# A fused attention and mixture block: a full step reordered on all engines by half chunks, with the square of row tile 0 on ScalarE

## The chip, the cores and the metric

One core of a Trainium2 chip. The metric is the device time of one execution in microseconds, the median of several runs; lower is better. The kernel is written by hand for each engine with semaphores, and works in fp32 with some fp16 and bf16 operands for matmuls.

## What is computed

The input x is (16, 256, 128): 16 sequences of T = 256 tokens, 128 features. The block is an attention layer with residual, then a mixture of eight experts with residual. Only the attention part is touched by the change:

```python
scores_euclid = einsum('bhtd,bhsd->bhts', q, k) / sqrt(D)          # H = 16 heads, D = 8
inner = -q_hyp[0] * k_hyp[0] + dot(q_hyp[1:], k_hyp[1:])           # per head, q and k lifted to a hyperboloid
mdot = maximum(-inner, 1 + 1e-6)
dist = arccosh(mdot)
scores_hyper = -(dist * dist) / curv_k                             # curv_k per head
scores = (1 - alpha) * scores_euclid + alpha * scores_hyper        # alpha per token and head
attn = softmax(where(causal, scores, -inf)) * spike_mask
y = attn @ v
```

The kernel gets arccosh as the logarithm of a sum of two square roots; so for each score it needs a product, a floor (the maximum), two square roots, their sum, a logarithm, the square of the logarithm times a factor per token and head, the sum with the Euclidean score, the row maximum, an exponential and the product with v.

## The kernel before

**Tiling.** A batch (one sequence) has 2 row tiles of 128 queries and 16 heads. Its scores are cut in six chunks of 128x1024 fp32 (`CHUNKS`): chunks 0 and 1 hold row tile 0 (8 heads each, 128 keys), chunks 2 to 5 row tile 1 (4 heads each, 256 keys). A chunk has two halves of 512 columns. `za` holds the chunks of two batches (by parity), `zb` one batch's second root. PSUM has two `score` buffers of one chunk each, two `tra` buffers of a half chunk each, `bld`, and `yps`, where y and the transposed maxima lie.

**Stages.** Step s works on three batches: s (new), b = s - 1, a = s - 2.
- Batch s: TensorE's `produce` writes the hyperbolic products (HYP) of chunk c into a `score` buffer; VectorE's `floor` (L1741) moves them to `zb`, called F0 to F5 in the prediction; ScalarE takes two square roots (L1450, L1453); `add_roots` adds them, chunks 0 and 1 on GpSimd (L705), 2 to 5 on VectorE (L1781); ScalarE's `log` (L1396) takes the logarithm.
- Batch b: VectorE's `square` (L1763) forms factor x v x v, one instruction per head, since the factor `acb` is a scalar per query and head; TensorE writes the Euclidean products (EUC) with the causal mask (L956, L964) into a `score` buffer; VectorE's `score_of` (L1774) adds them and gives the row maximum, M0 to M5 in the prediction; GpSimd's `split_max` (L691 to L701) splits the maxima into three bf16 terms; TensorE's `turn_max` (L995) transposes them; ScalarE's `evac_max` (L1410) copies them to `mrow`; TensorE's `turn` subtracts the maximum (L1010) and transposes the chunk (L1015) into `tra`, half by half; ScalarE's `exps` (L1403) takes the exponential; TensorE's `attend` (L1037) multiplies with v.
- Batch a: the last chunks' `turn`, `exps`, `attend`; then `feature_y` (ScalarE, L1416), `untangle` (TensorE, L1050), `normalise` (VectorE, L1747 to L1753).
- For batch s + 1 GpSimd builds operands: `upper` (L648) and `lower` (L655), HYP first, then EUC; SyncE transposes each kind with one DMA (L412) into `opd`. For batch s + 2 it forms the vectors. It also copies `acb` (`factors`, L664) and v (`values`, L671).

**What sets the order.** Each engine runs one queue in an order that `step` writes out by hand, and every hand-over is a semaphore. `items` gives the order in which the twelve products of a step use the two `score` buffers; product number pos waits until the user two places earlier is done (L970 on). In the old order these are the six floors, then the six scores. ScalarE's roots need one table set and its logarithms and exponentials another (`natural_log_exp_and_others`), so there are two table loads a step: ahead of L1450 and at L1455. GpSimd's waits on `z_ok` put `lower` and `upper` behind VectorE's `add_roots`. Step 0 has no batch b and a; step 16 (`drain`) runs the last scores beside the output projection. Steps 2 to 15 are full. After step 16 the experts follow; they aren't touched.

## Time and profile before

| what | value |
|---|---|
| time, median of 3 runs | 849.44 us (848.62 to 854.9) |
| the profiled execution | 850.94 us, of which the span of the trace is 848.9 us |
| granted TensorE clock, mean | 0.879 |
| attention steps 1 to 15 | about 92 to 620 us of the span |
| last attention stage and projection | about 620 to 690 us |
| experts | from about 690 us on |

Busy time is what the instructions of an engine occupy; PE is TensorE, DVE is VectorE, ACT is ScalarE, POOL is GpSimd. In a timeline, successive instructions of one engine overlap a little, so the difference of two starts is what an instruction costs in a queue. L12 is line 12 of the kernel.

### The profile page before, as it was taken

Reading aid. Unit: us, or ns where it says so; the run is one execution under the profiler, and the core shown is the slowest. Engines: PE = TensorE matmul, PEld = TensorE weight load, DVE = VectorE, ACT = ScalarE, POOL = GpSimd, SP = SyncE. Lnnn points to the kernel's source line nnn. Section 1 sums busy time; section 2 is a strip of 40 time slices with the busy share of each in tenths; the row PEclk is TensorE's granted clock in tenths of the full one; section 3 lists DMA queues with packets and bytes.
Section 4 is the critical chain, followed back from the end, with each engine's and each line's share of the span. In section 5 each row is a group of like instructions: output and inputs, shape, how many; then the busy total and the mean of one; then the engine's idle time right before and its main releaser. Section 6 shows DMA issues by size and latency. Waiting matters only on the chain. (4 is left out here: it accounts for less than half of the span.)

```text
span 848.9 us, 16957 instructions
## 1 busy us (share of the span) xinstructions
PE 618.5 (73%) x5202; PEld 495.1 (58%) x5202; DVE 737.2 (87%) x2388; ACT 592.4 (70%) x905; POOL 581.0 (68%) x1101
## 2 busy tenths in 40 slices
PE   3771147878788788798897888969799863299960
PEld 1430026656576576576676766757578763299950
DVE  4769999988999999999999999999989876068982
ACT  3769738796978978879789788796855531057762
POOL 5497347868778787777787787875653577217775
PEclk9985559899999999999999999999899865599995
DMA  4022012112021121111321311113300013765610
GB/s 119 1 51 49 0 13 39 26 26 51 17 35 27 26 51 26 27 27 26 51 26 26 51 26 26 27 26 79 101 9 1 2 64 135 243 203 170 201 55 20
DMA packets 86951, 46.20 MB, mean 54 GB/s; under 512 B 69947, under 2 KB 78526, under 8 KB 86864
## 3 DMA queue, kind: packets, MB, share of 16 engines
q1 hardware_dynamic: 84080, 38.72, 20.7%
q0 software_dynamic: 2784, 6.43, 2.1%
q8 instruction: 41, 0.67, 0.3%
q14 instruction: 46, 0.38, 0.2%
HBM read 20.72 MB, written 8.10 MB: 34 GB/s over the span
## 5 line engine op out<-in xcount | busy, mean ns | idle before, releaser
L1763 DVE SCALAR_TENSOR_TENSOR za<-za,acb 128x256 f32<-128x256 f32 (+1 forms) x512 | 200.6, 455 | 1.9 <-POOL acb L664 1.9
L1774 DVE CUSTOM_DVE_ANT_0 za<-score,za 128x256 f32<-128x256 f32 (+1 forms) x512 | 148.1, 351 | 2.4 <-issue 0.7
L956 PE MATMUL score<-opd 32*128 32x256 f16 (+1 forms) x1024 | 79.7, 254 | 87.5 <-DVE zb L1741 76.8
L1037 PE MATMUL yps<-pt,vone 128*72 128x128 f32 x1024 | 136.5, 291 | 0.0
L1037 PEld LDWEIGHTS yps<-pt,vone 128*72 128x72 f32 x1024 | 123.7, 154 | 8.6 <-issue 4.2
L1741 DVE TENSOR_SCALAR zb<-score 128x1024 f32<-128x1024 f32 x96 | 113.5, 1213 | 13.3 <-PE score L956 13.2
L1015 PE MATMUL tra<-ident,za 128*128 128x128 f32 x768 | 121.0, 282 | 0.0
L956 PEld LDWEIGHTS score<-opd 32*128 32x128 f16 x1024 | 30.4, 94 | 131.1 <-DVE zb L1741 103.1
L1450 ACT ACTIVATE za<-zb 128x1024 f32<-128x1024 f32 x96 | 100.2, 1043 | 6.5 <-DVE zb L1741 6.4
L1453 ACT ACTIVATE zb<-zb 128x1024 f32<-128x1024 f32 x96 | 101.5, 1057 | 3.0
L1010 PE MATMUL tra<-mrow,pick 128*128 128x256 bf16 (+1 forms) x512 | 76.0, 253 | 36.1 <-ACT pt L1403 16.1
L1396 ACT ACTIVATE za<-za 128x1024 f32<-128x1024 f32 x96 | 101.5, 1062 | 0.0
L705 POOL TENSOR_TENSOR za<-za,zb 128x1024 f32<-128x1024 f32 x32 | 75.2, 2372 | 35.6 <-DVE za L1763 33.7
L1410 ACT ACTIVATE mrow<-yps 12x128 bf16<-12x128 bf16 (+1 forms) x96 | 25.8, 269 | 97.8 <-PE yps L995 97.1
L1015 PEld LDWEIGHTS tra<-ident,za 128*128 128x128 f32 x768 | 90.9, 146 | 1.6
L655 POOL TENSOR_TENSOR stk<-vec,stk 128x256 f16<-128x256 f32 x128 | 86.3, 696 | 1.9
L1781 DVE TENSOR_TENSOR za<-za,zb 128x1024 f32<-128x1024 f32 x64 | 78.5, 1230 | 0.0
L1403 ACT ACTIVATE pt<-tra 128x512 f32<-128x512 f32 x128 | 69.8, 597 | 4.3 <-PE tra L1015 2.9
L1010 PEld LDWEIGHTS tra<-mrow,pick 128*128 128x128 bf16 x512 | 43.4, 101 | 47.5 <-issue 38.7
L648 POOL TENSOR_SCALAR stk<-vec 128x256 f16<-128x256 f32 x128 | 49.8, 416 | 24.4 <-DVE za L1763 23.7
L698 POOL TENSOR_TENSOR mrest<-mrest,mterm 128x4 f32<-128x4 f32 (+1 forms) x96 | 52.6, 548 | 7.7
L691 POOL CAST mterm<-mxs 128x4 bf16<-128x4 f32 (+1 forms) x96 | 23.9, 249 | 42.2 <-DVE mxs L1774 20.4
(267 smaller groups left out, 1334.7 us busy)
## 6 DMA issues: line engine op xcount, KB each, us to landing
za<-in_w SPq DMA_DIRECT2D x39, 256.0 KB, 3.2
za<-rows_d SPq DMA_DIRECT2D x39, 132.0 KB, 2.3
rows_d<-vec SPq DMA_DIRECT2D x9, 132.0 KB
out_x<-zb,za POOLq DMA_INDIRECT x39, 2.5
xin<-in_x SPq DMA_DIRECT2D x1, 512.0 KB, 4.7
opd<-stk SPq DMA_TRANSPOSE x32, 4.3
rows_d<-big,zb POOLq DMA_INDIRECT x32, 2.4
big<-in_wo SPq DMA_DIRECT2D x1, 256.0 KB
```

The source lines that it names most:

```text
L655: last = nc.gpsimd.tensor_tensor(low, given, high, ALU.subtract)
L956: last = nc.tensor.matmul(bank2[:, col:col + width], opd[32 * r:32 * r + 32, par, kind, 0, tt, g, :], opd[32 * r:32 * r + 32, par, kind, 1 ...
L1010: nc.tensor.matmul(tra[j][:, n * width:(n + 1) * width].rearrange("p (t q) -> p t q", q=P), pick[nh][:, head:head + 1].broadcast_to([P, P] ...
L1015: last = nc.tensor.matmul(tra[j][:, n * P:(n + 1) * P], za[:, par, c, j * 512 + n * P:j * 512 + (n + 1) * P], ident[:, :], start=False, st ...
L1037: last = nc.tensor.matmul(yps[0:YW, col:col + P], vflat[:, par, t, first:first + YW], weights_of(b, k)[:, n, :], start=(k == 0 and n == 0) ...
L1396: nc.scalar.activation(za[:, par, c, :], za[:, par, c, :], ACT.Ln).then_inc(l_ok, 1)
L1450: nc.scalar.activation(za[:, par, c, :], zb[:, c, :], ACT.Sqrt, scale=0.5 / (HS * HS)).then_inc(s1_ok, 1)
L1453: nc.scalar.activation(zb[:, c, :], zb[:, c, :], ACT.Sqrt, bias=1.0, scale=0.5 / (HS * HS)).then_inc(s_ok, 1)
L1741: V.tensor_scalar(zb[:, c, :], bank2[:, :], M_MIN * HS * HS, -HS * HS, ALU.max, ALU.add).then_inc(w_ok, 1)
L1763: last = V.scalar_tensor_tensor(v, v, acb[:, par, tt * H + h:tt * H + h + 1], v, ALU.mult, ALU.mult)
L1774: last = V.tensor_tensor_reduce(out=v, in0=bank2[:, col:col + width], in1=v, scale=1.0, scalar=-3.0e38, op0=ALU.add, op1=ALU.max, accum_ou ...
L1781: V.tensor_tensor(za[:, par, c, :], za[:, par, c, :], zb[:, c, :], ALU.add).then_inc(z_ok, 1)
```

## The change

On VectorE, `square` of chunks 0 and 1 is one multiplication of the chunk with `acb` repeated along the keys; the square itself is taken before by ScalarE in place, with a semaphore `ln_ok` between logarithm and square and `q_ok` behind it. All engines' orders of a full step are new: the products follow `MIXED`, floors (0) and scores (1) mixed; TensorE's `turn` and `attend` and ScalarE's `exps` can do one half; GpSimd splits the maxima in other places, copies `acb` earlier and builds the EUC operands behind the last maximum; VectorE's `normalise` is last. `turn_y(0)` waits for the `normalise` of step 15.

```diff
@@ -55,6 +55,7 @@
...
     ZV = NC_ - ZP
+    SQ = 2
     YW = H // 2 * (D + 1)
@@ -306,6 +307,8 @@
...
         l_ok = sem("l_ok")
+        ln_ok = sem("ln_ok")
+        q_ok = sem("q_ok")
         x_ok = sem("x_ok")
@@ -527,11 +530,14 @@
...
+        MIXED = (0, 0, 1, 0, 0, 1, 0, 0, 1, 1, 1, 1)
+
         def items(prev, work):
             if prev and work:
-                return [("floor", c) for c in range(NC_)] + [("mix", c) for c in range(NC_)]
+                kinds = [iter(range(NC_)), iter(range(NC_))]
+                return [(("floor", "mix")[k], next(kinds[k])) for k in MIXED]
             return [("floor" if work else "mix", c) for c in range(NC_)]
@@ -835,37 +841,35 @@
...
                     upper(s + 1, HYP)
+                split_max(b, bpar, 0)
+                factors(s, par, False)
+                pool.wait_ge(x_ok, b * NC_ + 2)
+                add_roots(s, par, 0)
+                if build:
                     lower(s + 1, HYP, 0, 2)
-                if work:
-                    pool.wait_ge(x_ok, b * NC_ + 2)
-                    add_roots(s, par, 0)
-                    add_roots(s, par, 1)
-                split_max(b, bpar, 0)
+                add_roots(s, par, 1)
                 split_max(b, bpar, 1)
+                split_max(b, bpar, 2)
                 if build:
...
                     lower(s + 1, HYP, 2, 4)
-                split_max(b, bpar, 2)
+                split_max(b, bpar, 3)
+                values(s, par, False)
+                split_max(b, bpar, 4)
+                split_max(b, bpar, 5)
                 if build:
...
                     upper(s + 1, EUC)
-                split_max(b, bpar, 3)
                 if build:
...
                     lower(s + 1, EUC, 0, 2)
-                split_max(b, bpar, 4)
                 if build:
...
                     lower(s + 1, EUC, 2, 4)
-                split_max(b, bpar, 5)
-                if work:
-                    factors(s, par, False)
                 if s + 2 < NB:
...
                     vectors(s + 2)
-                if work:
-                    values(s, par, False)
@@ -995,13 +999,13 @@
...
-            def turn(b, par, c):
+            def turn(b, par, c, halves=(0, 1)):
...
                 pe.wait_ge(mr_ok, b * NC_ + c + 1)
-                for j in range(2):
+                for j in halves:
                     k = 2 * c + j
@@ -1017,14 +1021,14 @@
...
-            def attend(b, par, c):
+            def attend(b, par, c, halves=(0, 1)):
...
                     pe.wait_ge(v_ok, 2 * b + 2)
-                for j in range(2):
+                for j in halves:
                     k = 2 * c + j
@@ -1054,7 +1058,7 @@
...
-                pe.wait_ge(y_ok, 2 * n + 2)
+                pe.wait_ge(y_ok, NB - 2 if n == 0 else 2 * n + 2)
                 if n < 3:
@@ -1120,39 +1124,47 @@
...
                     if has_two:
-                        turn(a, par, 5)
                         attend(a, par, 2)
+                        turn(a, par, 5, (0,))
                     prod(4)
                     prod(5)
+                    prod(6)
+                    prod(7)
+                    turn_max(b, bpar, 0)
                     if has_two:
                         attend(a, par, 3)
-                    prod(6)
-                    prod(7)
+                        turn(a, par, 5, (1,))
+                    prod(8)
+                    prod(9)
+                    prod(10)
                     if has_two:
                         attend(a, par, 4)
-                    prod(8)
-                    turn_max(b, bpar, 0)
-                    prod(9)
-                    turn(b, bpar, 0)
                     turn_max(b, bpar, 1)
+                    turn(b, bpar, 0, (0,))
                     if has_two:
-                        attend(a, par, 5)
-                    prod(10)
-                    turn(b, bpar, 1)
+                        attend(a, par, 5, (0,))
+                    turn(b, bpar, 0, (1,))
+                    turn_max(b, bpar, 2)
+                    turn(b, bpar, 1, (0,))
+                    if has_two:
+                        attend(a, par, 5, (1,))
+                    turn(b, bpar, 1, (1,))
+                    turn(b, bpar, 2, (0,))
+                    prod(11)
+                    produce(s + 1, 1 - par, build, True, 0, free=(s, users[-2]))
+                    turn_max(b, bpar, 3)
+                    turn(b, bpar, 2, (1,))
                     if has_two:
                         untangle(a)
-                    turn_max(b, bpar, 2)
                     attend(b, bpar, 0)
-                    turn(b, bpar, 2)
-                    prod(11)
-                    turn_max(b, bpar, 3)
-                    attend(b, bpar, 1)
-                    turn(b, bpar, 3)
-                    produce(s + 1, 1 - par, build, True, 0, free=(s, users[-2]))
+                    turn(b, bpar, 3, (0,))
                     turn_max(b, bpar, 4)
+                    turn(b, bpar, 3, (1,))
+                    produce(s + 1, 1 - par, build, True, 1, free=(s, users[-1]))
+                    attend(b, bpar, 1, (0,))
+                    turn_max(b, bpar, 5)
+                    attend(b, bpar, 1, (1,))
                     turn(b, bpar, 4)
-                    produce(s + 1, 1 - par, build, True, 1, free=(s, users[-1]))
-                    turn_max(b, bpar, 5)
                     return
@@ -1393,10 +1405,16 @@
...
                     act.wait_ge(z_ok, s * ZV + c - ZP + 1)
-                nc.scalar.activation(za[:, par, c, :], za[:, par, c, :], ACT.Ln).then_inc(l_ok, 1)
-
-            def exps(b, c):
-                for j in range(2):
+                v = za[:, par, c, :]
+                nc.scalar.activation(v, v, ACT.Ln).then_inc(ln_ok if c < SQ else l_ok, 1)
+
+            def square(s, par, c):
+                act.wait_ge(ln_ok, s * SQ + c + 1)
+                v = za[:, par, c, :]
+                nc.scalar.activation(v, v, ACT.Square).then_inc(q_ok, 1)
+
+            def exps(b, c, halves=(0, 1)):
+                for j in halves:
                     k = 2 * c + j
@@ -1498,18 +1516,36 @@
...
                     evac_max(s - 1, 0)
-                if has_two:
-                    exps(s - 2, 5)
-                for c in range(NC_):
-                    log(s, par, c)
-                    if has_two and c == 1:
+                    if has_two:
+                        exps(s - 2, 5)
+                    evac_max(s - 1, 1)
+                    log(s, par, 0)
+                    exps(s - 1, 0, (0,))
+                    square(s, par, 0)
+                    evac_max(s - 1, 2)
+                    exps(s - 1, 0, (1,))
+                    exps(s - 1, 1, (0,))
+                    log(s, par, 1)
+                    exps(s - 1, 1, (1,))
+                    if has_two:
                         feature_y(s - 2)
-                    if has_prev and c < 4:
-                        evac_max(s - 1, c + 1)
-                    if has_prev and c < 5:
-                        exps(s - 1, c)
-                if has_prev:
+                    log(s, par, 2)
+                    exps(s - 1, 2, (0,))
+                    evac_max(s - 1, 3)
+                    log(s, par, 3)
+                    exps(s - 1, 2, (1,))
+                    log(s, par, 4)
+                    evac_max(s - 1, 4)
+                    exps(s - 1, 3)
+                    log(s, par, 5)
                     evac_max(s - 1, 5)
+                    square(s, par, 1)
+                    exps(s - 1, 4)
+                else:
+                    for c in range(NC_):
+                        log(s, par, c)
+                        if c < SQ:
+                            square(s, par, c)
@@ -1755,9 +1791,17 @@
...
-                tt = CHUNKS[c][0]
-                dve.wait_ge(l_ok, b * NC_ + c + 1)
+                tt, rows, quads = CHUNKS[c]
                 dve.wait_ge(v_ok, 2 * b + 1)
+                if c < SQ:
+                    dve.wait_ge(q_ok, b * SQ + c + 1)
+                    n, width = len(quads), P * (tt + 1)
+                    v = za[:, par, c, :].rearrange("p (r g w) -> p r g w", r=2, w=width)
+                    a = acb[:, par, tt * H:(tt + 1) * H].rearrange("p (g r) -> p r g", r=4)
+                    a = a[:, rows[0]:rows[0] + 2, quads[0]:quads[0] + n]
+                    V.tensor_tensor(v, v, a.unsqueeze(3).broadcast_to([P, 2, n, width]), ALU.mult).then_inc(x_ok, 1)
+                    return
+                dve.wait_ge(l_ok, b * (NC_ - SQ) + c - SQ + 1)
                 for h, col, width in heads_of(c):
@@ -1977,41 +2021,42 @@
...
                 if has_prev and work:
+                    users = items(has_prev, work)
                     def low(c):
-                        floor(s, c, score[c % 2], True)
+                        floor(s, c, score[users.index(("floor", c)) % 2], True)
                     def top(c):
-                        score_of(b, bpar, c, score[c % 2])
-
+                        score_of(b, bpar, c, score[users.index(("mix", c)) % 2])
+
+                    square(b, bpar, 0)
                     low(0)
                     low(1)
-                    square(b, bpar, 0)
+                    square(b, bpar, 1)
+                    top(0)
                     low(2)
                     low(3)
-                    square(b, bpar, 1)
+                    top(1)
                     low(4)
+                    square(b, bpar, 2)
                     low(5)
...
                         factors_tail(2)
-                    top(0)
-                    top(1)
-                    square(b, bpar, 2)
-                    add_roots(s, par, 2)
                     top(2)
                     square(b, bpar, 3)
+                    square(b, bpar, 4)
+                    add_roots(s, par, 2)
+                    top(3)
+                    top(4)
                     add_roots(s, par, 3)
-                    top(3)
-                    square(b, bpar, 4)
+                    square(b, bpar, 5)
                     add_roots(s, par, 4)
-                    top(4)
-                    square(b, bpar, 5)
+                    top(5)
                     add_roots(s, par, 5)
...
                         normalise(s - 2)
-                    top(5)
                     return
```

## Rows read from the trace of the kernel before

**Rows 1.** Section 1 of the page: busy us, share of the span, instructions.

```profile
PE 618.5 (73%) x5202; PEld 495.1 (58%) x5202; DVE 737.2 (87%) x2388; ACT 592.4 (70%) x905; POOL 581.0 (68%) x1101
```

**Rows 2.** Windows: us, PE, PEld, DVE, ACT, POOL busy (instructions), clock, DMA share, GB/s.

```profile
170.30:206.80 36.50, 29.62 (x273) 23.51 (x272) 32.81 (x110) 29.86 (x42) 26.88 (x57) 0.95 0.16 30
311.40:345.40 34.00, 28.82 (x262) 22.86 (x262) 33.52 (x110) 28.86 (x39) 27.05 (x58) 0.95 0.17 32
```

**Rows 3.** Timeline of VectorE over one step: start us, us, instruction, idle before.

```profile
310.42 0.34 DVE L1747 RECIPROCAL rin<-bld 128x32 f32<-128x32 f32 x1
...
315.46 2.99 DVE L1763 SCALAR_TENSOR_TENSOR za<-za,acb 128x128 f32<-128x128 f32 x8
318.37 2.34 DVE L1741 TENSOR_SCALAR zb<-score 128x1024 f32<-128x1024 f32 x2
320.63 2.59 DVE L1763 SCALAR_TENSOR_TENSOR za<-za,acb 128x128 f32<-128x128 f32 x8
323.15 2.34 DVE L1741 TENSOR_SCALAR zb<-score 128x1024 f32<-128x1024 f32 x2
325.54 0.29 DVE L1774 CUSTOM_DVE_ANT_0 za<-score,za 128x128 f32<-128x128 f32 x1
...
328.92 1.67 DVE L1763 SCALAR_TENSOR_TENSOR za<-za,acb 128x256 f32<-128x256 f32 x4
330.50 1.22 DVE L1781 TENSOR_TENSOR za<-za,zb 128x1024 f32<-128x1024 f32 x1
331.64 0.42 DVE L1774 CUSTOM_DVE_ANT_0 za<-score,za 128x256 f32<-128x256 f32 x1
...
333.01 2.12 DVE L1763 SCALAR_TENSOR_TENSOR za<-za,acb 128x256 f32<-128x256 f32 x4
...
344.49 0.34 DVE L1747 RECIPROCAL rin<-bld 128x32 f32<-128x32 f32 x1
```

**Rows 4.** Timeline of ScalarE over the same step.

```profile
315.97 1.28 ACT L1450 ACT_TABLE_LOAD   x1
...
329.61 1.28 ACT L1455 ACT_TABLE_LOAD   x1
...
333.62 0.27 ACT L1410 ACTIVATE mrow<-yps 24x128 bf16<-24x128 bf16 x1 [0.40 <-PE yps L995]
333.92 1.09 ACT L1403 ACTIVATE pt<-tra 128x512 f32<-128x512 f32 x2
334.88 1.06 ACT L1396 ACTIVATE za<-za 128x1024 f32<-128x1024 f32 x1
335.83 0.59 ACT L1416 ACTIVATE ysb<-yps 72x512 f32<-72x512 f32 x1
```

**Rows 5.** Timeline of ScalarE in the prologue.

```profile
24.96 1.06 ACT L1329 ACTIVATE za<-big 128x1024 f32<-128x1024 f32 x1
26.04 1.28 ACT L1341 ACT_TABLE_LOAD   x1
```

**Rows 6.** Waits from 170 to 619 us: us in total, times, longest.

```profile
ACT mrow L1410 <- PE yps L995: 67.4, 52, 1.8
```

**Rows 7.** Timeline of TensorE over the same step.

```profile
307.61 1.97 PE L1037 MATMUL yps<-pt,vone 128*72 128x128 f32 x16
309.42 0.38 PE L1010 MATMUL tra<-mrow,pick 128*128 128x256 bf16 x2
...
310.07 0.38 PE L1010 MATMUL tra<-mrow,pick 128*128 128x256 bf16 x2
...
326.33 3.46 PE L1037 MATMUL yps<-pt,vone 128*72 128x128 f32 x16
```

**Rows 8.** Timeline of GpSimd: one half of `lower`.

```profile
332.37 1.30 POOL L655 TENSOR_TENSOR stk<-vec,stk 128x256 f16<-128x256 f32 x2
```

**Rows 9.** The tile opd, 300 to 380 us: its transposes.

```profile
DMA to landing us min/median/max: 4.2/4.3/4.3
```

**Rows 10.** Timeline of VectorE at the start of the last stage.

```profile
623.62 5.39 DVE L1763 SCALAR_TENSOR_TENSOR za<-za,acb 128x128 f32<-128x128 f32 x16 [1.91 <-POOL acb L664]
```

## The prediction

> **What bounds the kernel now.** I read the busy shares first: VectorE is busy for 87% of the span [rows 1]. A share is a mean over stages, so next I cut the span into steps. One full step is the distance between two reciprocals of `normalise`: 344.49 - 310.42 = 34.07 us [rows 3]; the fourteen steps with all three batches in flight (s = 2 to 15) run from about 134 to 619.7 us of the span, 34.7 us each on average, of which the plain ones take 34.0 to 34.9. In the window of such a step VectorE is busy 33.52 of 34.00 us, TensorE 28.82, ScalarE 28.86, GpSimd 27.05; in step 3 (170.3 to 206.8) VectorE is idle for 3.7 us and the step is longer [rows 2]. So VectorE's queue is the step. The list of waits shows where there is slack: over 449 us, 13 steps, ScalarE waits 67.4 us, 5.2 per step, for the transposed maxima [rows 6]. ScalarE's idle time costs nothing today, because VectorE sets the pace. It is what the change spends.
>
> **The change, part by part.**
>
> *Square of chunks 0 and 1 on VectorE.* Each was eight SCALAR_TENSOR_TENSOR of 128x128: by starts 318.37 - 315.46 = 2.91 and 323.15 - 320.63 = 2.52 us [rows 3]. Now each is one TENSOR_TENSOR over 128x1024 with one operand repeated. The nearest row is `add_roots`, 331.64 - 330.50 = 1.14 us for the same size [rows 3]. Below I bound it by that; above by what it replaces, 2.7. I take 1.14, since both are plain fp32 two-input operations of 1024 elements. VectorE saves 5.43 - 2.28 = 3.15 us per step. Its floor becomes 34.07 - 0.48 (idle) - 3.15 = 30.4 us.
>
> *Square on ScalarE.* Two ACTIVATE of 128x1024 per step. The same function and size stands in the prologue with 1.06 us [rows 5], as the logarithm of that size has [rows 4]. In a queue such an instruction costs 0.95 us (335.83 - 334.88, [rows 4]). So 1.9 us are added to 28.86 busy: ScalarE's floor becomes 30.8 us, above VectorE's. The bound passes to ScalarE, and the gain cannot exceed 34.07 - 30.8 = 3.3 us a step. Below nothing this cost can't be; its upper end is in the rivals (tables).
> The Trainium skill ("ScalarE: Activation LUTs", rules for kernel authors) says to do multiplications on VectorE and not on ScalarE. By it the squares would stay on VectorE as two more 1.14 us operations and its floor would be 32.7 us; by the rows ScalarE's 0.95 us is no dearer and falls into its idle time.
>
> *The new order.* What the floors allow is only had if nobody waits. I laid one step out, with time 0 at VectorE's first instruction of the step. VectorE: floor (320.63 - 318.37) / 2 = 1.13, score of row tile 0 (328.92 - 325.54) / 2 = 1.69 and of row tile 1 333.01 - 331.64 = 1.37, square of row tile 1 330.50 - 328.92 = 1.6, of which I make 1.7 because GpSimd lengthens some, wide square and `add_roots` 1.14, `normalise` some 0.9; in ScalarE's queue a maximum is 0.30, two exponentials 0.96, a logarithm 0.95; the root stage including its table load is 329.61 - 315.97 = 13.64, so a pair of roots 2.06, and the next load 1.28 [rows 3, 4]. TensorE: `attend` 309.42 - 307.61 = 1.81, I take 1.9, half a `turn` 310.07 - 309.42 = 0.65 [rows 7], a masked product about 0.65, an unmasked one 0.4.
> - VectorE: F0 to 2.3, F1 to 3.4, M0 from 4.5 to 6.2, F2 7.4, F3 8.5, M1 10.3, F4 11.4, F5 14.3, M2 15.7, squares 2 and 3 done at 19.1 with 4, `add_roots` 2 at 20.2, M3 21.6, M4 23.0, `add_roots` 3 at 24.1, M5 28.3, last 30.4. The mixed order of floors (F) and scores (M) puts 1.1 to 1.7 us of other work between a floor and the product that reuses its bank, where in the old order two floors stand alone; a masked product behind one floor (M1) can stall it 0.2 us.
> - ScalarE: the roots of chunk 5 can't begin before F5, so the root stage ends at 16.5 at the earliest, the table is loaded at 17.8. Then maximum 0 to 18.1, exponentials of the old chunk 5 to 19.1, maximum 1, logarithm 0 to 20.3, half 0, square 0 to 21.8, and so on.
> - TensorE must feed this: `turn(b,0)` at 18.5, `attend(a,5)` by halves, `turn(b,1)`, the last products at 24.1, then `produce` of the next step's F0. That one waits for the HYP operands of the next batch: GpSimd's second half of `lower` now stands behind `add_roots` 2 (20.2), takes 1.30, and the DMA transpose lands 4.3 us after its issue [rows 8, 9]: 25.8 against the 24.7 at which TensorE gets there. Behind the waiting `produce` are queued maximum 3, the second half of `turn(b,2)`, `untangle`, `attend(b,0)` (1.9) and `turn(b,3)`. ScalarE therefore gets maximum 4 about 0.9 us late, and the last exponentials, behind `attend(b,1)` and `turn(b,4)`, end at 35.4 instead of 34.0.
> - The ring then closes: 35.4 - 16.5 = 18.9 from the end of the roots to the last exponential, plus the 13.6 of the root stage: 32.5 us. VectorE, with 30.4 of work, waits for the rest at M0 and F3, whose products stand in TensorE's queue behind `turn(b,4)` and `turn(a,5)`.
>
> The ends for this step are 30.8 (no wait anywhere) and 34.7 (every microsecond taken away comes back as a wait). I take 32.5, the hand layout.
>
> *GpSimd.* It gets no new instruction. Its step is 27.05 busy, so 3.8 to 5 us are left. The maxima are split one or two places later behind `add_roots` and `lower`, still 1 us or more before TensorE reads them. EUC operands land in the following step and are needed a step later: nothing. Also at nothing: the new semaphores, the halves of `exps` and `attend` (same instructions), and the wait of `turn_y(0)` for the last `normalise`, once.
>
> *Outside the fourteen steps.* Step 1 has the squares on VectorE too, beside a queue that VectorE fills: -2.3 us. Step 0's two ScalarE squares fall into its 5 us of idle time. In the last stage VectorE waits 1.91 us for the copy of `acb`, then squares 16 times in 5.39 us [rows 10]; the copy is now early and the squares are 2.3. That would be 5 us, but TensorE's chain is dense there; I take 2 (between 0 and 5).
>
> **Sum.** A plain step goes from 34.4 to 32.5: 14 x 1.9 = 26.6; with 2.3 and 2 that is 31 us. The profiled execution took 850.94 us (span 848.9), so 820; the median of the runs lies 1.5 below it: 818.5, rounded to 818.
>
> **Rivals.**
> 1. *All hidden.* The transpose is in time because VectorE runs ahead of ScalarE, and only ScalarE's 30.8 to 31.2 is left. For it: 5.2 us of ScalarE's idle time is of one kind, the maxima [rows 6], and the halves attack just that. Against: all three engines would be over 90% busy in one ring. 14 x 3.4 + 4 = 52 us off: 798.
> 2. *The chain through TensorE takes the gain.* The wait for the transpose, the maximum and `turn` in turn, and `attend` at the lower clock: one `attend` takes 3.46 us where the others take 1.97 [rows 7], after idle time of TensorE; two such in the ring add 3 us to its 30.8. The step is 33.5 to 34.7; less 14 x 0.9 and 4, or none: 833 to 849.
> 3. *Slower: table loads.* If Square isn't in the table set that holds logarithm and exponential, each of the two squares brings a load before and one after it: 4 x 1.28 = 5.1 us on ScalarE per step. Its floor is 30.8 + 5.1 = 35.9, over today's 34.4; with the hand-offs 36.5. 14 x 2.1 = 29, less the 4 outside: 849.4 + 25, about 874. It decides as soon as one square costs more than 1.8 us extra. For it: no row shows Square under that set. Against: the load behind the prologue's Square is that of the next Exp, L1341 [rows 5], so Square shares at least one set with the roots. [...]
> 4. *The repeated operand is no cheaper.* If the wide multiply takes 2.7 us, VectorE's floor is 30.4 + 2 x 1.56 = 33.5: 14 x 0.9 = 13 and 1 to 2 outside, 835.
>
> **Chances.** The layout's case (805 to 830) 0.58; rival 1 0.15; rival 2 with 4 0.21; rival 3 0.06. A change under 1% (8.5 us) can't be told from none here. Faster by over 1% is the first two and most of the third, 0.88; within 1% 0.06; slower 0.06. The range 800 to 837 holds the first case, the upper part of rival 1 and the lower part of rival 2.
>
> **What would show it.** Per step: TENSOR_TENSOR rows of 1.2 us at the square's line, twice; ACTIVATE rows of 1.06 for Square and still two table loads; VectorE idle about 2 us, before scores and floors, released by TensorE; ScalarE over 92% busy, its waits for maxima down from 5.2 to under 2 us; a wait of TensorE at the first product of the next step, ended by the DMA, near 1 us. Four loads or more, a wide multiply over 2 us, or a step of 31 or of 34 us would prove the layout wrong, each at its own place.

## The result and the profile after

The changed kernel takes 876.84 us (median of 4 runs, 874.47 to 877.64), the kernel before beside it 850.78 (848.62 to 854.9): ratio 1.0296 [1.0249, 1.0343], slower by 3%. The forecast was 818, faster by 4%. The profiled execution took 876.14 us with a span of 874.4 and a mean granted clock of 0.839 (before 0.879).

Section 1 of the page, then two windows placed like those of before (columns as in [rows 2]):

```profile
PE 643.5 (74%) x5202; PEld 508.5 (58%) x5202; DVE 747.2 (85%) x2164; ACT 632.0 (72%) x937; POOL 587.8 (67%) x1101
```

```profile
311.40:345.40 34.00, 28.62 (x237) 21.97 (x235) 32.75 (x88) 28.66 (x37) 26.36 (x54) 0.85 0.16 28
348.90:385.40 36.50, 31.54 (x262) 24.17 (x261) 34.97 (x97) 31.34 (x42) 27.16 (x57) 0.86 0.18 31
```

VectorE runs fewer instructions (x88 against x110) and is as busy as before. Busy shares don't say why: something has made its instructions longer. I therefore cut each step at ScalarE's two table loads: the *root stage* runs from the load ahead of the roots to the load behind them, the *exp stage* on to the next step's first. Before, they take 13.64 [rows 4] and, in a plain step of 34.2, 20.6 us. After, they take 17.1 and 19.4 us, the mean of the twelve whole steps behind 177 us of the span: 36.4 us a step. So the loss is all in the root stage, and the exp stage did get shorter. The thirteenth root stage, that of step 15, takes 19.5 us for a reason of its own, shown below; the mean of all thirteen is 17.3.

ScalarE's timeline after, one root stage and the exp stage behind it:

```profile
332.97 1.04 ACT L1468 ACTIVATE za<-zb 128x1024 f32<-128x1024 f32 x1
334.04 1.06 ACT L1471 ACTIVATE zb<-zb 128x1024 f32<-128x1024 f32 x1
338.34 1.06 ACT L1468 ACTIVATE za<-zb 128x1024 f32<-128x1024 f32 x1 [3.24 <-DVE zb L1777]
...
340.50 1.28 ACT L1473 ACT_TABLE_LOAD   x1
...
344.37 0.27 ACT L1428 ACTIVATE mrow<-yps 24x128 bf16<-24x128 bf16 x1 [1.20 <-PE yps L999]
...
346.24 1.05 ACT L1414 ACTIVATE za<-za 128x1024 f32<-128x1024 f32 x1
...
359.82 1.28 ACT L1468 ACT_TABLE_LOAD   x1
```

The roots of chunk 5 wait 3.24 us for F5. VectorE's timeline shows what F5 stood behind:

```profile
329.81 1.22 DVE L1777 TENSOR_SCALAR zb<-score 128x1024 f32<-128x1024 f32 x1
330.95 6.16 DVE L1807 SCALAR_TENSOR_TENSOR za<-za,acb 128x256 f32<-128x256 f32 x4
337.03 1.21 DVE L1777 TENSOR_SCALAR zb<-score 128x1024 f32<-128x1024 f32 x1
...
354.13 1.22 DVE L1802 TENSOR_TENSOR za<-za,acb 128x1024 f32<-128x1024 f32 x1
...
358.80 1.23 DVE L1802 TENSOR_TENSOR za<-za,acb 128x1024 f32<-128x1024 f32 x1 [1.19 <-ACT za L1414]
```

The square of chunk 2, four instructions, takes 6.16 us; in [rows 3] it took 1.67. GpSimd in the same stretch:

```profile
330.36 2.36 POOL L711 TENSOR_TENSOR za<-za,zb 128x1024 f32<-128x1024 f32 x1
332.67 1.67 POOL L661 TENSOR_TENSOR stk<-vec,stk 128x256 f16<-128x256 f32 x2
334.30 2.52 POOL L711 TENSOR_TENSOR za<-za,zb 128x1024 f32<-128x1024 f32 x1
```

Four GpSimd instructions, four of VectorE: each of VectorE's stands until one of GpSimd's is over. The first of the square's four by itself, in a narrower window, ends at 333.00, 0.28 us behind GpSimd's first (332.72):

```profile
330.95 2.05 DVE L1807 SCALAR_TENSOR_TENSOR za<-za,acb 128x256 f32<-128x256 f32 x1
```

In the old order `add_roots` on GpSimd waited for the squares of chunks 0 and 1 and then lay beside floors and scores. The groups of VectorE's square from 170 to 619 us, before (L1763) and after (L1807), say how much it is (busy us, mean ns):

```profile
L1763 DVE SCALAR_TENSOR_TENSOR za<-za,acb 128x256 f32<-128x256 f32 x208 | 94.4, 513 | 0.0
```

```profile
L1807 DVE SCALAR_TENSOR_TENSOR za<-za,acb 128x256 f32<-128x256 f32 x192 | 134.3, 762 | 0.0
```

At 249 ns more each, 16 per step, that is 4.0 us per step: more than the 3.15 that the wide multiply saves. The Trainium skill ("SBUF — State Buffer", Who interferes with whom) says that a VectorE instruction with two SBUF inputs and a GpSimd one that reads SBUF contend for a shared port pair, and that whichever issued first holds it for its whole instruction while the other waits. The trace agrees: over all of it such an instruction of VectorE takes 0.48 us in the median and 2.67 at most (duration in ns, min/median/max):

```profile
L1807 DVE SCALAR_TENSOR_TENSOR za<-za,acb x256: 468/476/2673, 106.7 to 672.0; 128x256 f32<-128x256 f32 x128
```

The waits from 170 to 640 us (us in total, times, longest):

```profile
ACT za L1468 <- DVE zb L1777: 40.0, 12, 3.6
...
ACT mrow L1428 <- PE yps L999: 12.2, 13, 1.3
DVE za L1802 <- ACT za L1414: 12.2, 13, 1.2
```

ScalarE's waits for maxima fell from 67.4 [rows 6] to 12.2 us, as the change's order should bring about; a new wait of 40.0, for the floors, came up. TensorE in the same root stage:

```profile
330.51 3.53 PE L1041 MATMUL yps<-pt,vone 128*72 128x128 f32 x16
...
338.30 0.61 PE L960 MATMUL score<-opd 32*128 32x256 f16 x4 [2.95 <-DVE zb L1777]
...
340.62 3.56 PE L1041 MATMUL yps<-pt,vone 128*72 128x128 f32 x16
```

In this step two `attend` take 3.5 us, behind idle time, where before it was one of 3.46 [rows 7]; a fast one takes 1.97.

The thirteenth root stage begins late. ScalarE's timeline, the first root of step 15:

```profile
622.20 1.06 ACT L1468 ACTIVATE za<-zb 128x1024 f32<-128x1024 f32 x1 [5.88 <-DMA opd<-stk]
```

In both kernels ScalarE waits there, once, for the last EUC operands (`act.wait_ge(opd_ok, 32 * NB)`, ahead of the roots of step 15). Before, they had landed by then: that root stage takes 13.64 like the others. Now GpSimd builds them behind the last maximum, their transpose is issued at 616.2, 5.88 us go by, and the stage takes 19.5. All variants of the new order below have this wait, from 0.5 us (e3) to 6.5 us (e5); no kernel in the old order has it.

### The profile page after: what moved, and what is told of

Same layout as the page of the kernel before. It is cut to its first block, busy times and chain, and to the rows that moved or that the text cites. A ratio compares the mean times of both kernels' runs of the same rounds, so it can differ in the third digit from the quotient of the medians.

```text
span 874.4 us, 16852 instructions
## 1 busy us (share of the span) xinstructions
PE 643.5 (74%) x5202; PEld 508.5 (58%) x5202; DVE 747.2 (85%) x2164; ACT 632.0 (72%) x937; POOL 587.8 (67%) x1101
## 4 chain that ended last, share of the span: by engine, by line
PE 37%; DVE 30%; POOL 11%; issue 10%; DMA 4%; ACT 2%; SPq 0%; POOLq 0%; DVEq 0%; ACTq 0%
PE yps L1041 15%; DVE za L1807 12%; PE tra L1019 7%; DVE za L1818 5%; DVE zb L1777 5%; PE tra L1014 4%; POOL out_x L892 4%; PE score L960 4%; POOL rows_d L776 3%; DMA opd<-stk 3%; PE score L968 2%; POOL zb L782 2%; PE score L1275 1%; PE yps L999 1%; PE score L940 1%
## 5 line engine op out<-in xcount | busy, mean ns | idle before, releaser
L960 PE MATMUL score<-opd 32*128 32x128 f16 (+1 forms) x1024 | 84.7, 267 | 122.9 <-DVE zb L1777 83.6
L1807 DVE SCALAR_TENSOR_TENSOR za<-za,acb 128x256 f32<-128x256 f32 x256 | 168.0, 719 | 0.0
L1041 PE MATMUL yps<-pt,vone 128*72 128x128 f32 x1024 | 159.7, 319 | 0.0
L1041 PEld LDWEIGHTS yps<-pt,vone 128*72 128x72 f32 x1024 | 143.3, 173 | 4.7
L661 POOL TENSOR_TENSOR stk<-vec,stk 128x256 f16<-128x256 f32 x128 | 102.5, 827 | 34.5 <-DVE za L1825 33.0
L697 POOL CAST mterm<-mxs 128x4 bf16<-128x4 f32 (+1 forms) x96 | 38.4, 400 | 58.4 <-DVE mxs L1818 46.6
L1421 ACT ACTIVATE pt<-tra 128x512 f32<-128x512 f32 x128 | 72.9, 596 | 5.8 <-PE tra L1019 3.1
L1802 DVE TENSOR_TENSOR za<-za,acb 128x1024 f32<-128x1024 f32 x32 | 41.8, 1306 | 17.6 <-ACT za L1414 17.6
L707 POOL CAST mterm<-mrest 128x4 bf16<-128x4 f32 (+1 forms) x96 | 42.4, 442 | 16.1 <-POOL mrest L704 16.1
L968 PE MATMUL score<-maskb,identb 128*128 128x256 bf16 (+1 forms) x192 | 51.4, 356 | 0.0
```

The lines of the kernel that those rows point to most:

```text
L661: last = nc.gpsimd.tensor_tensor(low, given, high, ALU.subtract)
L960: last = nc.tensor.matmul(bank2[:, col:col + width], opd[32 * r:32 * r + 32, par, kind, 0, tt, g, :], opd[32 * r:32 * r + 32, par, kind, 1 ...
L1041: last = nc.tensor.matmul(yps[0:YW, col:col + P], vflat[:, par, t, first:first + YW], weights_of(b, k)[:, n, :], start=(k == 0 and n == 0) ...
L1807: last = V.scalar_tensor_tensor(v, v, acb[:, par, tt * H + h:tt * H + h + 1], v, ALU.mult, ALU.mult)
```

## The experiments

Stages (means of 13 stages in us; in the new order that of step 15 is among them, which adds up to 0.5 to the root column), the granted clock over ten full steps, and the times. Three ideas are set against each other in the expectations. The *port theory*: the loss is the square of chunk 2 held up beside GpSimd. The *hand-off theory*, later *ring theory*: the waits of the hand-overs set the step, whatever VectorE has to do; each chunk's maximum goes from VectorE over GpSimd, TensorE and ScalarE and back to TensorE, and these rounds with ScalarE's root stage close a ring. The *clock theory*: idle time lowers TensorE's granted clock, and what it does next takes longer. The kernel before, run beside these, took 850.1 to 853.5 us.

| run | what it is | root | exp | clock | us | ratio |
|---|---|---|---|---|---|---|
| before | | 13.6 | 21.0 | .96 | 850.8 | |
| after | | 17.3 | 19.4 | .87 | 876.8 | 1.030 |
| e1 | after, square 2 earlier | 16.0 | 21.7 | .86 | 887.0 | 1.041 |
| e2 | old order, ScalarE squares | 13.6 | 22.6 | .92 | 870.7 | 1.021 |
| e3 | new order, VectorE squares | 16.3 | 21.1 | .87 | 889.2 | 1.042 |
| e4 | after, GpSimd waits for square 2 | 14.1 | 23.0 | .91 | 879.8 | 1.031 |
| e5 | e4, operands early | 15.3 | 20.3 | .93 | 864.5 | 1.015 |
| e6 | e1, operands and `turn` early | 14.9 | 20.7 | .90 | 858.3 | 1.009 |
| e7 | before, fewer squares | 13.6 | 22.6 | .91 | 865.6 | 1.018 |
| e8 | after, operands early | 15.4 | 19.9 | .92 | 856.3 | 1.006 |
| e9 | e8, `turn(a,5)` ahead | 15.2 | 20.0 | .91 | 853.7 | 1.001 |
| e10 | e9, F5 ahead of square 2 | 14.1 | 21.3 | .92 | 855.9 | 1.003 |
| e11 | e10, maximum 1 early | 14.1 | 22.2 | .91 | 867.8 | 1.016 |
| e12 | e2, TensorE filled | 13.6 | 20.9 | 1.00 | 843.5 | .991 |
| e13 | e9, TensorE filled | 15.1 | 20.1 | .99 | 855.6 | 1.004 |
| e14 | e10, TensorE filled | 14.0 | 21.3 | 1.00 | 853.4 | 1.002 |
| e15 | before, TensorE filled | 13.6 | 20.8 | .98 | 850.0 | .997 |
| e16 | e14, maximum 1 early | 14.0 | 22.2 | 1.00 | 866.0 | 1.016 |

**e1: the square of chunk 2 away from `add_roots`.** VectorE's order:

```diff
                     square(b, bpar, 1)
+                    square(b, bpar, 2)
...
                     low(4)
-                    square(b, bpar, 2)
                     low(5)
```

> The changed kernel with VectorE's square of chunk 2 moved ahead of the first score, so that GpSimd's add_roots and lower no longer lie beside it. Port theory (each of the four instructions of that square waits out one whole GpSimd instruction, 6.1 instead of 1.6 us a step): the square is back at 1.6 to 1.8 us, the step falls from 36.5 to 32 to 33 us, the time to 815 to 830. Hand-off theory (the new order itself, with TensorE's waits and its lower clock, makes the step long, and the slow square only fills a gap): the step stays over 35.5, the time over 860.

887: over 860, as the hand-off theory had it, and far from the port theory's 815 to 830. The square came down to 2.54 us, but the root stage only to 16.0, where ScalarE's last roots now wait for `turn(a, 5)` on TensorE (25.4 us in 12 steps), and the exp stage grew by 2.3.

**e2 and e3: the two halves of the change alone.** e2 is the old order with `SQ = 2`: ScalarE's squares, VectorE's wide multiply. e3 is the new order with `SQ = 0`.

> The order of before with only the squares of chunks 0 and 1 on ScalarE. Port theory: GpSimd's add_roots lies beside floors and scores as before, VectorE loses 3.15 us of a full queue, ScalarE is at 30.8 us: step 31.5 to 33, time 805 to 830. Hand-off theory: the maxima's round over GpSimd, TensorE and ScalarE is the bound without the new order: step over 33.5, time over 835.

> The new order without ScalarE's squares: VectorE squares chunks 0 and 1 head by head at its step's start. Port theory: the slow square of chunk 2 stays at 6 us, VectorE gets 3.2 us more work and saves the 1.2 us for which it waits for ScalarE's square: step about 38.5, time 895 to 910. Hand-off theory: VectorE has room, the time stays within 10 us of the changed kernel's 877.

Against the 850.1 us of the kernel before beside them both lose: e2 21 us, e3 39. e3 lies between the theories: a little under what the port theory gave and a little over the rival's. e2's 871 lies in the hand-off theory's range, but that theory named no reason for a loss, and the port has no part in it: root stage 13.6, as before, with VectorE busy 310.6 us of 362.1 in ten steps where before it was 336.3 of 342.6. VectorE, which I had called the bound, has 2.6 us a step less to do, and the step is longer.

**e4: GpSimd waits for square 2.** `pool.wait_ge(x_ok, b * NC_ + 2)` becomes `+ 3`: `add_roots` 0 and 1 start behind square 2.

> The changed kernel with GpSimd's add_roots waiting until VectorE's square of chunk 2 is done as well (one count more on the same semaphore). Port theory: the square is at 1.6 us, add_roots starts 2 us later and still ends before ScalarE needs it: step 32 to 33.5, time 815 to 835. Hand-off theory: no gain, over 860, or slower still by the later maxima.

VectorE's square and GpSimd's `add_roots` behind it, in e4:

```profile
333.99 1.67 DVE L1807 SCALAR_TENSOR_TENSOR za<-za,acb 128x256 f32<-128x256 f32 x4
335.73 2.36 POOL L711 TENSOR_TENSOR za<-za,zb 128x1024 f32<-128x1024 f32 x1 [4.36 <-DVE za L1807]
```

The square takes 1.67 us and the root stage, over the twelve stages ahead of step 15, 13.8 us instead of 17.1, so the port theory holds for the root stage: 3.3 us of it were the blocked square. It doesn't hold for the time, which is 880, not 815 to 835 (the hand-off theory had over 860): the exp stage is 3.5 us longer. TensorE's timeline of e4:

```profile
352.58 0.41 PE L960 MATMUL score<-opd 32*128 32x128 f16 x8 [2.15 <-DMA opd<-stk]
...
353.99 3.58 PE L1041 MATMUL yps<-pt,vone 128*72 128x128 f32 x16
...
358.15 0.22 PE L999 MATMUL yps<-identb,mterm 128*12 128x128 bf16 x1
```

This is the wait for the transpose that the prediction had at 1.1 us: 2.15 here, 26.9 in 12 steps, and the `attend` behind it takes 3.58 instead of 1.91.

**e5, e6, e8: the operands early.** On GpSimd, in all three (e6 is e1 with it and `turn(a, 5)` ahead of `attend(a, 3)`; e8 is the changed kernel with it alone):

```diff
                 if build:
-                    lower(s + 1, HYP, 0, 2)
+                    lower(s + 1, HYP, 0, 4)
                 add_roots(s, par, 1)
...
-                if build:
-                    pool.wait_ge(z_ok, s * ZV + 1)
-                    lower(s + 1, HYP, 2, 4)
```

> e4_gpsimd_waits_square2 with GpSimd's whole HYP lower ahead of its second add_roots, no longer behind VectorE's add_roots, so that the operand transpose is issued some 8 us earlier. Transpose theory (in e4 TensorE waits 2.15 us for it at the next step's first product, its clock then falls and the attend behind it takes 3.6 instead of 1.9 us, all of it in ScalarE's exponential stage): the step falls by 3 to 4 us to 33 to 34, time 830 to 845. Rival, maxima theory (the stage is long because GpSimd's split maxima come late behind add_roots): less than 1 us a step, time over 865; the later split of maximum 1 even adds.

> e1_square2_early with the HYP lower early as in e5, and both halves of turn(a,5) ahead of attend(a,3), for which ScalarE's last roots waited 2.1 us and VectorE's score of chunk 2 4.0 us in e1. If port, transpose and this turn are the three costs of the new order, the hand layout's 32.5 us a step is left: 815 to 830. If ScalarE's and TensorE's ring has still other waits, over 840.

> The changed kernel with the HYP lower early as in e5 and nothing else. In the changed kernel the slow square of chunk 2 makes the step long, and TensorE meets the transpose in time in most steps: port theory expects less than 10 us of gain, 865 to 880. Transpose theory alone would expect 30 us or more.

e5 takes 15.4 us off e4, all in the exp stage (23.0 to 20.3): so the transpose wait, with what it drags behind it, cost 2.6 us a step once the port was out of the way. 1.3 come back as a longer root stage, where VectorE waits 4.05 us for a product behind a slow `attend`, and so 864 is far from the 830 to 845 expected. e6, with the port, the operands and `turn` all mended, is at 858 and not under 840: other waits are left. e8 takes 20.5 us off the changed kernel by a single edit. It does more than the port theory expected and less than the transpose theory, and its gain is in the root stage (17.3 to 15.4; the exp stage is 0.5 longer): the edit also parts square 2 from the second `add_roots`, and the square takes 3.77 us instead of 6.16. So the blocked square cost time and not only a stage; and in the changed kernel the transpose cost next to nothing (TensorE waits 1.3 us for it in 12 steps).

**e7: the kernel before with less VectorE work.** It leaves out seven of the eight head squares of chunks 0 and 1.

```diff
-                for h, col, width in heads_of(c):
+                for h, col, width in heads_of(c)[:1 if c < 2 else None]:
```

> The kernel before, leaving out seven of the eight head squares of chunks 0 and 1 (the scores of those heads are not squared and scaled), with nothing added on ScalarE: VectorE has 4.7 us less a step. Theory VectorE-bound, on which the prediction rests: the step falls by about 3.5 to 4.7 us, time 785 to 800. Ring theory (ScalarE's root stage of 13.6 us, the table load and an exponential stage of 19 us in which ScalarE and TensorE wait for each other are already a ring of 34 us beside VectorE's full queue): no gain, 845 to 860, or slower by TensorE's lower clock.

866 us: slower by 1.8% with 4.8 us a step less on VectorE (busy 287.9 us in ten steps, before 336.3). The ring theory holds, its clause on the clock too. TensorE's timeline of e7:

```profile
334.22 0.59 PE L1010 MATMUL tra<-mrow,pick 128*128 128x128 bf16 x4 [5.00 <-ACT xin L1403]
334.60 1.06 PE L1015 MATMUL tra<-ident,za 128*128 128x128 f32 x4
```

and of the kernel before at the same place:

```profile
331.94 0.38 PE L1010 MATMUL tra<-mrow,pick 128*128 128x128 bf16 x4 [0.62 <-ACT xin L1403]
332.15 0.61 PE L1015 MATMUL tra<-ident,za 128*128 128x128 f32 x4
```

With a faster VectorE, TensorE is done with its products sooner, stands idle for 5.0 us instead of 0.6 until the root stage ends, and then runs the `turn` that opens the exp stage at 1.06 for 0.61 us: the granted clock from 334.20 to 335.70 is 0.50, the 1.2 GHz level. In e2 it is 4.1 us of idle time and the same 1.06:

```profile
336.66 0.58 PE L1013 MATMUL tra<-mrow,pick 128*128 128x128 bf16 x4 [4.14 <-ACT xin L1412]
337.04 1.06 PE L1018 MATMUL tra<-ident,za 128*128 128x128 f32 x4
```

e2 and e7 have the same stages (13.6 and 22.6) and nearly the same clock (0.92 and 0.91), though ScalarE has two squares a step more in e2 and VectorE 2.3 us more: neither engine's work sets this step.

**e9, e10, e11: the rest of the new order.** e9 puts `turn(a, 5, (1,))` and product 8 ahead of `attend(a, 3)`, which in e8 runs at 3.58 us with the last half `turn` of the root stage behind it. e10 puts F5 ahead of square 2, e11 splits maximum 1 ahead of `add_roots` 1.

> e8_after_operands_early with the second half of turn(a,5) and the product of chunk 2's score ahead of attend(a,3), which runs at TensorE's lower clock in 3.6 us and for which ScalarE's last roots waited 0.9 us a step. Ring theory (the step is ScalarE's root stage of 13.6, the load of 1.3 and an exponential stage of 19.0, plus what makes either wait): 0.5 to 1 us less a step, 840 to 850. If the ring is not what sets the step, within 3 us of e8's 856.

> e9_turn5_ahead with VectorE's floor of chunk 5 ahead of the square of chunk 2, which GpSimd lengthens from 1.6 to 3.8 us in e8. Port theory: where F5 was late for ScalarE's last roots, up to 1 us less a step against e9, 830 to 845. Ring theory alone: if F5 is in time in e9, no change, or slower because the first score of row tile 1 and its maximum come later.

> e10_floor5_first with GpSimd's split of maximum 1 ahead of its second add_roots. In e8 ScalarE waited 1.06 us a step for the transposed maximum 1 at the start of its exponential stage. Ring theory: that stage falls from 19.0 to 18 us, the step by 1 us against e10, so 15 us off. Rival: the wait moves on to the next chunk, under 5 us.

e9 brings 2.6 us, as the rival had it: one wait goes, another comes. In e10 the root stage falls by 1.1 us, to 13.65 in the twelve stages ahead of step 15, and the exp stage takes it all back, which is the ring's answer. e11 is slower than e10 by 12, which neither theory had.

**e12 to e16: TensorE kept at work.** `fill` writes small constant transposes into a corner of `bld` that nobody reads; they change no result. e12 is e2 with 44 of them in the idle gap:

```diff
+            def fill(b, count):
+                reuse(pe, y_ok, b)
+                for _ in range(count):
+                    nc.tensor.transpose(spare, identb[:, 0:32], identb[:, :])
...
                     prod(9)
+                    if has_two:
+                        fill(a, 44)
                     turn(b, bpar, 0)
```

e15 is the kernel before with 10 of them there; e13, e14 and e16 have 53 a step (4, 18, 5, 16 and 10 ahead of or behind the products from 6 to 10) on top of e9, of e10, and of e10 with e11's edit.

> e2_old_order_act_square with 44 small transposes of a constant (into a free corner of bld, read by nobody) on TensorE between the product of chunk 3's score and turn(b,0), where it idled 4.1 us and its clock then was at the lower level. Clock theory (less VectorE work makes TensorE wait longer for ScalarE, its clock falls, and turn(b,0) takes 2.7 instead of 1.4 us at the head of the exponential stage): that stage falls by 1 to 1.6 us and the time to 848 to 858. Rival, order theory (the squares and hand-offs themselves make the stage longer): no change, 868 or more.

> e9_turn5_ahead with 53 such transposes a step in the gaps of TensorE's queue in the root stage (4, 18, 5, 16 and 10 of them). Clock theory: both attends of this stage take 1.9 instead of 2.9 to 3.6 us, the score of chunk 2 and maximum 1 are no longer late, the step falls from 34.7 to 32.5 to 33.5, the time to 825 to 840. Rival: the step is held by VectorE (its square of chunk 2 lies beside GpSimd's instructions, 4.8 us, and F5 is late by 1.9 us): within 5 us of e9's 854.

> e10_floor5_first with the same transposes. Clock theory as in e13: the exponential stage falls from 21.3 to about 19, the root stage stays at 13.6 to 14.1: step 32.5 to 33.5, 820 to 840. Rival: VectorE's late score of chunk 2 and the maximum behind it keep the exponential stage over 20.5: over 845.

> The kernel before with 10 of the small transposes a step ahead of turn(b,0), where its TensorE idles 0.6 us. It is the control of e12: the clock of its steps is 0.96 already. Clock theory: within 5 us of before, 847 to 855, so that e12's gain of 9 us over before is the squares' together with the clock's. If the fill alone brings e12's gain: 841 to 846.

> e14_floor5_fill with GpSimd's split of maximum 1 ahead of its second add_roots, as in e11 but with TensorE's clock held. GpSimd theory (at full clock the exponential stage of the new order waits 2.1 us for maximum 1 behind GpSimd's add_roots): the stage falls from 21.3 to about 19.5, the time to 825 to 840. If e11's loss of 12 us came from the order and not from the clock: again 865.

e12, TensorE's timeline:

```profile
323.66 2.63 PE L998 MATMUL bld<-identb 128*32 128x128 bf16 x44
327.87 0.38 PE L1020 MATMUL tra<-mrow,pick 128*128 128x128 bf16 x4 [1.58 <-ACT xin L1421]
328.09 0.61 PE L1025 MATMUL tra<-ident,za 128*128 128x128 f32 x4
```

The idle time is 1.6 us instead of 4.1, the clock stays at its 2.4 GHz level (granted 1.00 over ten steps, 0.92 in e2), the `turn` takes 0.61, and 27 us come back: 870.7 to 843.5, more than the 848 to 858 expected. Ten steps of e2, then of e12 (columns as in [rows 2]):

```profile
211.80:573.90 362.10, 288.79 (x2622) 230.75 (x2620) 310.57 (x951) 307.74 (x411) 278.27 (x570) 0.92 0.18 30
208.80:552.50 343.70, 295.99 (x3062) 238.15 (x3060) 311.18 (x951) 307.56 (x411) 278.50 (x570) 1.00 0.18 32
```

That shows the clock as the cause of e2's loss, in a change that adds work only. e12 is also faster than both kernels, 0.9906 [0.9871, 0.994]. Yet its plain step is 34.4 us, against 34.2 before: its gain lies outside the plain steps. Its first root load behind 200 us of the span comes 4.6 us sooner (208.8 against 213.4), ten steps then take 343.7 against 342.6 us, and what follows is 3.9 us shorter (289.0 against 292.9). The 4.6 us can't be put down to the squares: e15, which has the old ones, gets there at 208.6. e15 as a whole is within the interval of no change, as before hardly has the gap.

e13 and e14 reach 0.99 and 1.00. Against e9 and e10, e13 loses 1.9 us and e14 gains 2.6, within what the intervals leave open, and as the rivals had it: the new order's rest is not the clock. e16 is as slow at 1.00 as e11 is at 0.91, so my theory that e11 lost by the clock fell; it is the order of GpSimd's queue. e13 shows what holds it, on TensorE and on VectorE:

```profile
333.96 0.23 PE L1003 MATMUL yps<-identb,mterm 128*24 128x128 bf16 x1 [2.05 <-POOL mterm L707]
```

```profile
323.10 3.77 DVE L1821 SCALAR_TENSOR_TENSOR za<-za,acb 128x256 f32<-128x256 f32 x4
...
329.30 5.34 DVE L1821 SCALAR_TENSOR_TENSOR za<-za,acb 128x256 f32<-128x256 f32 x8
```

Maximum 1 waits 2.05 us for its split, which stands behind GpSimd's `add_roots`, and squares 3 and 4 take 5.34 us where eight such take 3.25 in the changed kernel. Putting the maximum first (e16) moves `add_roots` onto squares 3 and 4.

## Why the prediction was wrong, point by point

- **"VectorE's queue is the step", and "ScalarE's idle time costs nothing today": the reading that failed first.** It was read from a busy share of 33.5 in 34.0 us. The runs show a second bound of the same length: ScalarE's root stage of 13.6 us and an exp stage of about 20.6, in which maximum, `turn`, exponential and `attend` of a chunk follow one another about every 4 us. e12 takes 2.5 us a step off VectorE at an undisturbed clock (311.2 busy in 343.7 us) and the plain step doesn't shorten. That this isn't ScalarE's added 1.9 us rests on e2 and e7, whose steps are alike with and without it; e7 at an undisturbed clock wasn't run. The waits for maxima were part of this ring: in the old order they could not be spent.
- **GpSimd priced by its queue alone ("It gets no new instruction"), and the square of row tile 1 at 1.7 us: the step that made it slower.** The square measured 6.16 us beside GpSimd. F5 was due at 14.3 in the layout and the root stage at 13.6 us long; it became 17.1. e4, which only takes the overlap away, brings it to 13.8: the price was 3.3 us a root stage, or 12 x 3.3 = 40 us. The thirteen root stages are 47 us longer in all, these 40 and the 5.9 of step 15 among them, and the exp stages 21 shorter: the loss of 26. e8, which takes 2.4 us off the blocked square, is 20.5 us faster. e4 itself is no faster, as it lays the transpose bare: the two prices lie over each other and don't add up. I had moved the instructions of each queue and not asked which of another engine they come to lie beside.
- **"EUC operands land in the following step and are needed a step later: nothing": a term put at nothing that cost 5.9 us.** It holds for the steps in which only TensorE reads them. In step 15 ScalarE waits for the last of them ahead of its roots, 5.88 us, with GpSimd now building them behind the last maximum.
- **The transpose: right in place, wrong in size.** Forecast as 1.1 us with 0.9 for ScalarE. It stayed covered in the changed kernel, whose port wait made TensorE late; laid bare in e4 it was 2.15 us, and with the slower `attend` behind it 2.6 us of the exp stage (e5).
- **The clock: only in rival 2, at two slow `attend`.** After the change the granted clock over ten steps is 0.87 (before 0.96) and in the step shown two `attend` take 3.5 us, before one. That a faster VectorE itself opens a gap on TensorE and so makes the next stage slower, shown by e2, e7 and e12, I had not seen.
- **What was right.** The wide multiply: forecast 1.14, measured 1.22 with its overlap (mean 1.32 with blocked ones). The square on ScalarE: 1.05 us. Two table loads a step, so rival 3 is refuted, though its figure of 874 is within 3 us of what was measured: a number that fits shows no mechanism. ScalarE's waits for maxima: under 2 us as forecast (12.2 in 13 steps). The exp stage: 18.9 forecast from the roots' end, 19.4 measured. The layout gave 32.5 = 13.6 + 18.9; the kernel has 36.4, from 17.1 and 19.4.
- **Outside the steps** I forecast 2.3 us off ahead of them and 2 behind. Ahead of them nothing shows: the root load of step 3 stands at 177.9 in both kernels. Behind the last root stage the changed kernel has 239.9 us left and the kernel before 243.5: 3.6 off, within the 0 to 5 given. That the squares did it isn't shown: e2, which has them too, has 243.0 left.

What stays open: why the mended new order (e9, e13, e14) stops at 34.7 to 35.0 us a step and not at 32.5. (In their times, 853 to 856, the wait ahead of the root stage of step 15 has 4 to 6 us; none of them is without it.) GpSimd's late maximum and the lengthened squares are seen in the traces, but e16 shows that one can't be moved without the other, and no run parts them. A GpSimd without `add_roots` wasn't tried.

## What to carry to other kernels

When a queue is reordered, write down for each instruction with two SBUF operands on VectorE which GpSimd instructions will lie beside it, and price each short one at a whole instruction of the other engine. A busy share near 100% names one bound and excludes no other: add up the ring of hand-overs too, and test it by leaving work of the busy engine out (e7) before speeding it up. Where an engine becomes faster, look at who is idle in its stead: if that is TensorE, the clock of the next stage is part of the price. And for an operand that is now built later, look up every wait on its semaphore, the one of the last step too.

## What was not expected of the hardware

- Four instructions of 0.48 us took 6.16 us beside four of GpSimd: the block falls on each instruction anew, so the square cut in four paid four times. The wide multiply of 1.22 us took 1.72 at most in this kernel.
- Work that computes nothing made a kernel faster: 44 transposes, 2.63 us of TensorE a step, took e2's 871 us to 843.5, with the granted clock up from 0.92 to 1.00.
- What TensorE's idle time costs shows in the stage behind it: behind 4.1 us (e2) and 5.0 us (e7) of it the `turn` ran at a granted clock of 0.50, the 1.2 GHz level, and took 1.06 us; with the gap filled (e12) it ran at 1.00 and took 0.61.
